# A last tail by token halves: two PSUM banks for y, four downs done half by half, and the residual moved from GpSimd to VectorE

### What does this kernel compute?

```python
def body(out, xs):                       # over 32 routed experts
    Wgu, Wd, we = xs
    gate, up = jnp.split(x @ Wgu.T, 2, axis=-1)
    y = jax.nn.silu(gate) * up @ Wd.T
    return (out + we[:, None] * y, None)
out, _ = jax.lax.scan(body, out0, (gate_up_proj[:E_R], down_proj, routed_w))   # out0 = x * zero_w
...
x = x + _layernorm(_L0_ffn_ref(_layernorm(x, axis=-1), ...), axis=-1)
```

### What was edited?

It touches the last sequence alone. Its y goes to two banks by token halves (columns 0 to 255 in y_ps, 256 to 511 in the second bank of score_ps), so that each of its 16 downs is two matmuls of 256 columns. Downs 12 to 15 are done first for the first half, then for the second, and all of them in the place of down 15. ScalarE copies y in halves, TensorE turns the second half into another bank (work_a), VectorE adds and takes statistics by halves. In the tail VectorE computes ffn * rstd + x1 tile by tile as soon as the power is there, ScalarE adds the shift to each tile, and the store goes out in two halves of 128 KB. GpSimd no longer adds the last residual.

```diff
--- before.py
+++ after.py
@@ -56,6 +56,7 @@
     PARTS = 3
     HALF = NB // 2
     HT = TILES // 2
+    LAST = NSEQ - 1
     STAGES = [(hf, gp) for gp in range(HG // 2) for hf in range(2)]
     NSTAGE = len(STAGES)
     GB, HB = 6, 4
@@ -85,6 +86,7 @@
         up_ps = (up_even, up_odd)
         score_ps = ctx.enter_context(nc.psum_tensor("score_ps", [P, 2, 512], F32))
         work_a, work_b = bank("work_a"), bank("work_b")
+        y_second = score_ps[:, 1]
         score_flat = score_ps[:].rearrange("p a c -> p (a c)")
         turn_ps = (gate_ps, up_even, up_odd, y_ps)
 
@@ -201,8 +203,8 @@
         route_in = [sem(f"route_in_{r}") for r in range(RING)]
         gate_done, up_done, silu_ready, gated_ready, hidden_ready, down_done = map(sem, (
             "gate_done", "up_done", "silu_ready", "gated_ready", "hidden_ready", "down_done"))
-        y_t_ready, y_turned, zero_part_ready, y_moments_ready, y_rstd_ready, ffn_n_ready, res_ready = map(sem, (
-            "y_t_ready", "y_turned", "zero_part_ready", "y_moments_ready", "y_rstd_ready", "ffn_n_ready", "res_ready"))
+        y_t_ready, y_turned, y_pow_ready, y_sum_ready, y_half_done, zero_part_ready, y_moments_ready, y_rstd_ready, ffn_n_ready, res_ready = map(sem, (
+            "y_t_ready", "y_turned", "y_pow_ready", "y_sum_ready", "y_half_done", "zero_part_ready", "y_moments_ready", "y_rstd_ready", "ffn_n_ready", "res_ready"))
 
         def turn_target(n, gu, down):
 
@@ -325,6 +327,12 @@
             def store(e):
                 sp.wait_ge(res_ready, e + 1)
                 sp.dma_start(out[bass.ds(e, 1)].rearrange("a (j p) h -> p (a j) h", p=P), res).then_inc(out_done, 16)
+
+            def store_last():
+                for half in range(2):
+                    sp.wait_ge(res_ready, LAST + HT * (half + 1))
+                    sp.dma_start(out[LAST, half * HT * P:(half + 1) * HT * P].rearrange("(j p) h -> p j h", p=P),
+                                 res[:, half * HT:(half + 1) * HT]).then_inc(out_done, 16)
 
             def keep(b):
 
@@ -367,7 +375,10 @@
                     if a is not None and a + 1 < NSEQ and slot == SP_AT["x"]:
                         load_x(a + 1)
                     if late is not None and slot == SP_AT["store"]:
-                        store(late)
+                        if late == LAST:
+                            store_last()
+                        else:
+                            store(late)
                     if b is not None and slot == SP_AT["keep"]:
                         keep(b)
 
@@ -376,7 +387,7 @@
                 step(a, a - 1, a - 2, a - 1)
             step(None, NSEQ - 1, NSEQ - 2, NSEQ - 1)
             step(None, None, NSEQ - 1, None)
-            sp.wait_ge(out_done, 16 * (NSEQ + 1))
+            sp.wait_ge(out_done, 16 * (NSEQ + 2))
 
         @block.gpsimd
         def _(pool):
@@ -443,7 +454,10 @@
 
             def tail_deviations(e):
                 pool.wait_ge(y_moments_ready, e + 1)
-                ordered(inverse_deviation(y_var, y_neg, y_rstd, y_part))
+                ordered(pool.tensor_tensor(y_rstd[:], y_var[:], minus_half[:], ALU.pow))
+                if e == LAST:
+                    pool.sem_inc(y_pow_ready, 1)
+                ordered(pool.tensor_tensor(y_part[:], y_neg[:], y_rstd[:], ALU.mult))
                 pool.tensor_tensor(y_shift[:], y_part[:], excess_kept, ALU.subtract).then_inc(y_rstd_ready, 1)
 
             def tail_residual(e):
@@ -476,7 +490,7 @@
                         if late is not None:
                             if at == POOL_AT["tail_deviations"]:
                                 tail_deviations(late)
-                            if at == POOL_AT["tail_residual"]:
+                            if at == POOL_AT["tail_residual"] and late != LAST:
                                 tail_residual(late)
 
             run_steps(pool, step)
@@ -571,13 +585,29 @@
                 act.activation(silu_sb[:, p % 2, :], gate_ps[:], ACT.Silu).then_inc(silu_ready, 1)
 
             def take_y(e, a):
-                act.wait_ge(down_done, (e + 1) * PAIRS)
+                if e == LAST:
+                    act.wait_ge(y_half_done, 1)
+                else:
+                    act.wait_ge(down_done, (e + 1) * PAIRS)
                 if a is not None:
                     act.wait_ge(k_lo_ready, a + 1)
-                act.activation(y_t[:], y_ps[:], ACT.Copy).then_inc(y_t_ready, 1)
+                if e == LAST:
+                    for half in range(2):
+                        cols = slice(half * HT * P, (half + 1) * HT * P)
+                        act.activation(y_t[:, cols], (y_ps, y_second)[half][:, cols], ACT.Copy).then_inc(y_t_ready, 1)
+                        if half == 0:
+                            act.wait_ge(down_done, (e + 1) * PAIRS)
+                else:
+                    act.activation(y_t[:], y_ps[:], ACT.Copy).then_inc(y_t_ready, 1)
 
             def tail_norm(e):
                 act.wait_ge(y_rstd_ready, e + 1)
+                if e == LAST:
+                    for j in range(TILES):
+                        act.wait_ge(y_sum_ready, j + 1)
+                        act.activation(res[:, j, :], ffn_n[:, j, :], ACT.Identity,
+                                       bias=y_shift[:, j:j + 1]).then_inc(res_ready, 1)
+                    return
                 normalise(ffn_n, lambda j: ffn[:, j, :], y_rstd, y_shift, ffn_n_ready)
 
             def step(a, b, late, early):
@@ -776,14 +806,32 @@
                                   ALU.mult).then_inc(gated_ready, 1)
 
             def tail_statistics(e):
+                turned_y, turned_last = (w[:].rearrange("p (j h) -> p j h", j=TILES) for w in (work_b, work_a))
                 dve.wait_ge(y_turned, e + 1)
                 dve.wait_ge(kept_in, 16 * (e + 1))
                 dve.wait_ge(out_done, 16 * (e + 1))
-                ordered(dve.tensor_tensor(ffn, work_b[:].rearrange("p (j h) -> p j h", j=TILES),
-                                          zero_kept, ALU.add))
-                ordered(statistics(y_stats, y_moments, lambda j: ffn[:, j, :]))
+                if e == LAST:
+                    for half in range(2):
+                        js = slice(half * HT, (half + 1) * HT)
+                        dve.wait_ge(y_turned, e + 1 + half)
+                        ordered(dve.tensor_tensor(ffn[:, js], (turned_y, turned_last)[half][:, js], zero_kept[:, js], ALU.add))
+                        for j in range(half * HT, (half + 1) * HT):
+                            last = dve.bn_stats(y_stats[:, j, :], ffn[:, j, :])
+                    ordered(last)
+                    for j in range(TILES):
+                        last = dve.bn_aggr(y_moments[:, j, :], y_stats[:, j, :])
+                    ordered(last)
+                else:
+                    ordered(dve.tensor_tensor(ffn, turned_y, zero_kept, ALU.add))
+                    ordered(statistics(y_stats, y_moments, lambda j: ffn[:, j, :]))
                 with_eps(y_var, y_moments).then_inc(work_b_free, 1)
                 negative_mean(y_neg, y_moments).then_inc(y_moments_ready, 1)
+                if e == LAST:
+                    dve.wait_ge(y_pow_ready, 1)
+                    for j in range(TILES):
+                        dve.scalar_tensor_tensor(out=ffn_n[:, j, :], in0=ffn[:, j, :], scalar=y_rstd[:, j:j + 1],
+                                                 in1=x1_kept[:, j, :], op0=ALU.mult,
+                                                 op1=ALU.add).then_inc(y_sum_ready, 1)
 
             def step(a, b, late, early):
                 steps[0] = 0
@@ -1009,8 +1057,29 @@
                 three_products(up_ps[p % 2][:], gu_hi[:, p, 1, :], gu_lo[:, p, 1, :], x2_hi[:], x2_lo[:],
                                True, True).then_inc(up_done, 1)
 
+            def last_down(p, half):
+
+                cols = slice(half * HT * P, (half + 1) * HT * P)
+                return pe.matmul((y_ps, y_second)[half][:, cols], down_t[:, p, :], hidden[:, p % HB, cols],
+                                 start=(p == 0), stop=(p == PAIRS - 1), skip_group_check=True)
+
             def expert_down(e, p):
                 n = e * PAIRS + p
+                if e == LAST:
+                    if p < PAIRS - HB:
+                        pe.wait_ge(hidden_ready, n + 1)
+                        if p == 0:
+                            pe.wait_ge(y_t_ready, e)
+                        last_down(p, 0)
+                        last_down(p, 1).then_inc(down_done, 1)
+                    if p == PAIRS - 1:
+                        for q in range(PAIRS - HB, PAIRS):
+                            pe.wait_ge(hidden_ready, e * PAIRS + q + 1)
+                            last = last_down(q, 0)
+                        last.then_inc(y_half_done, 1)
+                        for q in range(PAIRS - HB, PAIRS):
+                            last_down(q, 1).then_inc(down_done, 1)
+                    return
                 pe.wait_ge(hidden_ready, n + 1)
```

(5 more changed lines are left out.)

### What did one profiled run look like?

How to read it: one execution, slowest core, us unless ns; L and a number is a source line. 1 busy time by engine, 2 the same in 40 slices (tenths; PEclk the granted TensorE clock), 3 DMA queues, 4 the chain that set the end, 5 groups by cost and what they waited for, 6 DMA issues and landing times.

```text
span 287.5 us, 5615 instructions
## 1 busy us (share of the span) xinstructions
PE 232.1 (81%) x2079; PEld 155.4 (54%) x2079; DVE 183.4 (64%) x485; ACT 134.0 (47%) x214; POOL 121.5 (42%) x130
## 2 busy tenths in 40 slices
PE   0565578638797999999979999999799679999950
PEld 0244367326554775756546756555566446666620
DVE  3248889528878575699698548996956382443330
ACT  2432242664278146851883667348641743342202
POOL 4030000340163339536236676263465544776513
PEclk9998557975889799999999999999999999999985
DMA  7926910104333673234355713333546105617201
GB/s 149 191 52 155 182 43 5 36 1 104 122 74 91 207 210 103 49 93 138 72 157 165 212 59 79 113 104 91 150 158 190 28 9 149 192 39 249 68 1 36
DMA packets 41069, 31.10 MB, mean 108 GB/s; under 512 B 17962, under 2 KB 32082, under 8 KB 41042
## 3 DMA queue, kind: packets, MB, share of 16 engines
q1 hardware_dynamic: 36290, 28.85, 37.2%
q10 hardware_dynamic: 4608, 1.64, 3.1%
q0 software_dynamic: 144, 0.26, 0.7%
HBM read 22.98 MB, written 1.31 MB: 84 GB/s over the span
## 4 chain that ended last, share of the span: by engine, by line
PE 38%; DVE 22%; ACT 14%; issue 8%; SPq 6%; POOL 6%; DMA 5%; POOLq 1%; DVEq 0%; ACTq 0%
PE y_ps L1017 11%; SPq L291 5%; DVE row_max L691 4%; PE gate_ps L996 3%; PE gate_ps L998 3%; PE gate_ps L997 3%; DVE pair_sb L775 3%; ACT x L498 2%; DMA qk_parts<-qk_split 2%; DVE probs L696 2%; ACT pair_sb L571 2%; ACT L571 2%; ACT probs L537 2%; DVE q_own L681 2%; DVE probs_t L702 2%
## 5 line engine op out<-in xcount | busy, mean ns | idle before, releaser
L441 POOL TENSOR_TENSOR pair_sb<-pair_sb,route_wide 128x512 f32<-128x512 f32 x64 | 81.8, 1283 | 76.1 <-DMA route_wide<-route_dram 39.0
L571 ACT ACTIVATE pair_sb<-gate_ps 128x512 f32<-128x512 f32 x64 | 38.2, 597 | 76.7 <-PE gate_ps L998 76.1
L1017 PE MATMUL y_ps<-pair_sb,down_t 128*128 128x512 f32 x128 | 66.7, 608 | 0.0
L996 PE MATMUL gate_ps<-x_hi,gu_hi 128*128 128x512 f32 x64 | 43.5, 679 | 6.7 <-ACT pair_sb L571 6.6
L775 DVE TENSOR_TENSOR pair_sb<-pair_sb,up_even 128x512 f32<-128x512 f32 x32 | 21.9, 685 | 32.7 <-ACT pair_sb L571 24.6
L775 DVE TENSOR_TENSOR pair_sb<-pair_sb,up_odd 128x512 f32<-128x512 f32 x32 | 21.8, 681 | 17.8 <-POOL pair_sb L441 7.7
L996 PEld LDWEIGHTS gate_ps<-x_hi,gu_hi 128*128 128x128 f32 x64 | 12.3, 193 | 24.9 <-ACT pair_sb L571 12.6
L1017 PEld LDWEIGHTS y_ps<-pair_sb,down_t 128*128 128x128 f32 x128 | 22.4, 192 | 6.1 <-issue 2.6
L997 PE MATMUL gate_ps<-x_hi,gu_lo 128*128 128x512 f32 x64 | 25.7, 401 | 0.0
L998 PE MATMUL gate_ps<-x_lo,gu_hi 128*128 128x512 f32 x64 | 25.6, 401 | 0.0
L929 PE MATMUL score_ps<-band_bf,ident_bf 128*128 128x512 bf16 x32 | 14.3, 446 | 10.3 <-DVE probs L696 8.2
(11 more groups left out here) (164 smaller groups left out, 413.5 us busy)
## 6 DMA issues: line engine op xcount, KB each, us to landing
route_wide<-route_dram SPq DMA_DIRECT2D x128, 128.0 KB, 3.1
qk_parts<-qk_split SPq DMA_DIRECT2D x48, 68.0 KB, 2.1
carry_kept<-carry_kept SPq DMA_DIRECT2D x4, 514.0 KB, 4.7
x_sb<-in_L_attn_x SPq DMA_DIRECT2D x4, 256.0 KB, 3.2
pair_sb<-in_L_ffn_gate_up_proj SPq DMA_DIRECT2D x4, 256.0 KB, 6.7
carry_kept<-in_L_ffn_gate_up_proj ACTq DMA_DIRECT2D x4, 256.0 KB, 5.4
heads_out<-in_L_attn_x SPq DMA_DIRECT2D x4, 256.0 KB, 3.6
out<-tail_sb SPq DMA_DIRECT2D x4, 256.0 KB, 2.9
```

Of the source, the lines that this page charges most:

```text
L441: pool.tensor_tensor(hidden[:, p % HB, :], gated[:, n % GB, :], route_wide[:, n % RING, :], ALU.mult).then_inc(hidden_ready, 1)
L571: act.activation(silu_sb[:, p % 2, :], gate_ps[:], ACT.Silu).then_inc(silu_ready, 1)
L996: pe.matmul(ps, w_hi, a_hi, start=start, stop=False)
L1017: pe.matmul(y_ps[:], down_t[:, p, :], hidden[:, p % HB, :], start=(p == 0), stop=(p == PAIRS - 1)).then_inc(down_done, 1)
```

### How fast was the old version?

| | |
|---|---|
| median of 3 runs (lowest to highest) | 289.46 us (289.27 to 290.03) |
| profiled execution, its time | 289.34 us |
| its span, first to last instruction | 287.5 us |
| TensorE busy | 232.1 us (81%) |
| TensorE busy from 236 to 272 us of the span | 35.99 of 36 us, granted clock 1.00 |
| TensorE busy from 277 to 287.5 us | 0.66 of 10.5 us, granted clock 0.59 |
| GpSimd busy | 121.5 us (42%) |

### What was expected?

The end was taken as bound by TensorE, gapless until its last down at 276.48 us, then an 11 us serial tail. Terms +1.1 -0.7 -1.3 -0.3 = -1.2 us gave 288.3 us, range 287.1 to 289.3.

### Did it help?

The edit saved 1.2% of the run time.

| | before | changed |
|---|---|---|
| median | 290.57 us of 22 runs (288.96 to 294.96) | 287.78 us of 22 runs (284.10 to 293.63) |
| changed / before | | 0.9876 (0.9850 to 0.9903) |
| changed / before, measured a second time | | 0.9916 (0.9865 to 0.9967) |
| span of the profiled execution | 287.5 us | 287.8 us |

The account below looks back on a forecast made before the run.

Parts of the forecast that it names:

- the split costs TensorE 1.1 us: Last sequence's 16 downs: each about 0.93 us split instead of 0.86, +1.1 us; zero if half passes take exactly half.
- Copy, turn, add and statistics by halves: From TensorE's last down to the statistics' end: first copy under the second downs, VectorE starts after half a turn, -0.7 us.
- The residual off the chain: After the power: VectorE's products run ahead of ScalarE's shift (about 1.65 us), the residual's 1.26 falls away, -1.3 us with its wait.
- The store in halves: At the span's end: the store's 2.7 us shortens with half of it already on its way, -0.3 us.
- The rival in the prediction: Downs: doubled weight loads don't hide, 0.2 us more each, 3.2 loss against 2.3 gain, 290.4 us; slower given 0.06.

### Why was the prediction wrong in its size and right in its direction?

**The main cause of the outcome.** The kernel became faster since its serial tail got 2.3 us shorter: from the end of the last up product to the end of the span it was 15.33 us before and 13.02 and 13.1 us in two traces of the change. With only the residual on VectorE, the shift on ScalarE and the store in two halves that stretch was 13.4 us and the kernel took 0.9938 (0.9893 to 0.9983) of the time before; with only the two banks and the work by halves it was 15.0 us and the kernel took 0.9998 (0.9953 to 1.0043). By these stretches some five sixths of the gain come from the new end of the tail (residual, shift and store together); the times agree, but their intervals are too wide to give the shares.

**That the split costs TensorE 1.1 us: wrong, and this is the step that failed.** The prediction took a pass of 256 columns to last as long as a float32r pass of gate or up, 0.23 us, so that each down would cost 0.07 us more. A half down of two passes takes 0.43 us, exactly half of 0.86, and with the split alone a pair of gate, up and down still took 2.26 us; from the fourth route weights to the last up product it was 36.75 us with eleven split downs and with eleven whole ones. The chain of the kernel before had passes shorter still. Where TensorE was fed, its four turns of 128 columns took 0.11 us each, with a weight load for each:

```profile
250.03 0.44 PE work_b L1023 x4
```

That is a quarter of the 0.43 us of a float32 pass of 512 columns, as the widths are to each other, and so a pass of 256 columns could have been priced at 0.215 us from that trace. (The loads of those turns are recorded as 0.14 us, against 0.19 for a down's, so that they alone don't settle what a load costs; the split downs do.) What the gate passes of 0.23 us show is the price of their own form, a float32r pass of 512 columns, and not a floor set by the weight load. The Trainium skill, "TensorE: Matmul & The Clock Gate", section "LDWEIGHTS (loading the stationary operand)", has the load's time go by the number of weight columns, which for 128 columns gives an estimate of 0.107 us. By that rule the load is shorter than a pass of 0.21 us. The trace records 0.19 us for such a load, longer than by the rule, and the measurement decides; it too is shorter than the pass, and where TensorE was fed the passes of the half downs took 0.22 us.

**What the order half by half costs: left out of the sum.** Behind the last up product TensorE took 4.79 us instead of 4.31. The weighing of the last pair on GpSimd (1.27 us) waits for a free buffer, that is for the down of the fourth pair before it. In whole downs TensorE reached that pair late enough: in the kernel before the weighing ended at 274.46, over 1 us ahead of the last down, which ran from 275.62 to 276.48.

```profile
273.20 1.26 POOL L441 TENSOR_TENSOR pair_sb<-pair_sb,route_wide 128x512 f32<-128x512 f32 x1 [0.96 <-PE y_ps L1017]
```

Half by half it got there 0.2 us too early and stood still, and the first half down after the stop took 0.70 instead of 0.43 us. That makes +0.48 us, against the 0.35 or so that the prediction had for those five downs within its wrong 1.1.

**Copy, turn, add and statistics by halves, -0.7 us: right, -0.83.** The first copy lies under the second downs, and VectorE works on one half while the other is copied and turned. With the wait above only 0.3 us of it is left, so that the halves, the larger part of the diff, bring about a tenth of a per cent.

**The residual off the chain, -1.3 us: right in kind, -1.48.** The add of 1.26 us on GpSimd is gone. ScalarE's four operations took 1.28 and not the forecast 1.65 us, 0.39 us each against 0.48, with the scale read from a tile left out (-0.37). GpSimd's two small operations behind the power ended 0.2 us later: half of that is a longer first one (0.31 us instead of 0.20), half the gap ahead of it, where the changed kernel signals VectorE. Whether VectorE at work beside them or the signal lengthens them was not tried. So the forecast came close partly by luck: the add and its gap gave -1.33, and two terms that it did not have, -0.37 and +0.22, partly cancel.

**The store in halves, -0.3 us: nearly right, -0.4 to -0.5.** From the last arithmetic to the end of the span it was 2.70 us before, and 2.2 to 2.3 in three traces with two stores of 128 KB; from issue to landing it was 1.8 us instead of 2.3, before and then after:

```profile
out<-tail_sb SPq DMA_DIRECT2D x1, 256.0 KB, 2.3
```

```profile
out<-tail_sb SPq DMA_DIRECT2D x2, 128.0 KB, 1.8
```

The Trainium skill, "DMA: Bandwidth & Descriptors", section "Anatomy of one DMA — SWDGE (gpsimd) path", fits one transfer by about 2.0 us and its bytes over 436 GB/s, for a queue of GpSimd, which gives an estimate of 0.3 us for 128 KB less. The landing measured here on SyncE's queue fell by 0.5, and that decides.

**The sum and the range.** The prediction had +1.1 and -2.3 us, and so -1.2, 288.3 us in a range of 287.1 to 289.3. The terms as measured are +0.48, -0.83, -1.48 and -0.48, together -2.31 us. Of the 1.1 us between the forecast -1.2 and the tail's -2.3, the down products are 0.6 and the other three terms 0.5. Taken from 289.46 that would be 287.15, at the very edge of the range. The ratio of 0.9876 stands for 285.9 us, and its interval (-2.8 to -4.3 us) doesn't hold the 2.3 us of the tail; the second measurement, 0.9916 (0.9865 to 0.9967), does, and so does the difference of the means of all runs, -2.5 with 1.0 to either side (288.14 against 290.68, or 0.991, which would make 286.9 of 289.46). What is beyond the tail's 2.3 us is therefore not shown to be an effect of the change. The traces show none ahead of the tail: at the fourth route weights the changed kernel stood at 238.03 and 235.97 us, and four kernels without the change or with a part of it at 235.42 to 237.66. The rival in the prediction, weight loads that don't hide and 290.4 us, fell with the price of the split: with the split alone the downs took as long as whole.

### What carries over to other kernels?

At the end of a kernel, count the serial operations between the last matmul and the store, and ask of each whether an idle engine can do its work ahead of the value that arrives last: here ffn * rstd + x1 needed only the power, and adding the shift behind it took 1.28 us where scale and shift had taken 1.65. To cut the last products by column halves is free while TensorE is fed, but look at what feeds the last of them: reaching the last pair sooner only helps if the engine that prepares it is done. And price a shorter pass by passes of the same kind at other widths (here 0.11 us for 128 columns and 0.43 for 512), not by passes of another kind that have a similar length.

### What did the runs show of the hardware that was not expected?

- A float32 down of 256 columns takes 0.43 us and one of 512 columns 0.86 us, at a granted clock of 1.00 and with a weight load of about 0.2 us for each pass. Twice as many loads cost nothing here.
- ScalarE's Identity on 128x128 with a bias from a tile took 386 ns, and with both scale and bias from tiles 478 ns.
- The same instructions reach the same point at different times. The copy of the first route weights started at 69.80 to 73.78 us in six traces, and that of the fourth at 235.42 to 238.03. The granted clock from 40 to 80 us was 0.74 to 0.86 in them, but not in the order of the times, so what moves them stays open. A single pair of profiled spans, 287.5 and 287.8 us here, can hide a gain of 2.3 us.
